# Causal attention by query tiles, with output projection and second layer norm inside the core

### What does this kernel compute?

```python
def attn(x, Wq, Wk, Wv, Wproj, lq1, lk1, lq2, lk2):
    q = (x @ Wq.T).reshape(B, T, 2 * H, hd);  k = (x @ Wk.T).reshape(B, T, 2 * H, hd)
    v = (x @ Wv.T).reshape(B, T, H, 2 * hd)
    q = apply_rotary(rmsnorm(q), cos, sin);   k = apply_rotary(rmsnorm(k), cos, sin)
    scores = einsum('bhqd,bhkd->bhqk', q / sqrt(hd), k)
    attn = softmax(where(causal, scores, -inf)).reshape(B, H, 2, T, T)
    lam = exp(sum(lq1 * lk1)) - exp(sum(lq2 * lk2)) + LAMBDA_INIT
    attn = attn[:, :, 0] - lam * attn[:, :, 1]
    out = layernorm(einsum('bhqk,bhkd->bhqd', attn, v)) * (1.0 - LAMBDA_INIT)
    return out.reshape(B, T, C) @ Wproj.T
# ffn: a router picks 4 of 16 heads for each batch entry; full attention over them, head width 64
x = x + 0.5 * ffn(layernorm(x));  x = x + attn(layernorm(x));  x = x + 0.5 * ffn(layernorm(x))
```

### What does the change do?

The core goes by two query tiles at a time, (7, 8), (15, 0), (14, 1), ... (9, 6), and takes all 8 head pairs of those two. Keys are turned from SBUF into reg_a during the projections and stay there for all heads; values stay in big_b in rows of 1040 columns. As soon as all heads of a tile are normalised, it is turned, and its output projection runs in quarters of 256 columns, each in one of the three score buffers, placed between two query tiles, with a lag of 12 places; the residual add, second layer norm and its transposes follow inside the core. Statistics of that layer norm go by batch-norm statistics on VectorE, no longer by squares on ScalarE. The second ffn reads the turned tiles where they were put, in one or two matmuls for 512 columns. The diff, cut:

```diff
+QT_PAIRS = [(7, 8)] + [(15 - i, i) for i in range(7)]
+QT_ORDER = [qt for two in QT_PAIRS for qt in two]
+CORE_TILES = [(d, p, side) for d in range(NH) for p in range(NH) for side in range(2)]
+CORE_BLOCKS = [(i, kt) for i, (d, p, side) in enumerate(CORE_TILES) for kt in range(QT_PAIRS[d][side] + 1)]
-QT_ORDER = [qt for i in range(NT // 2) for qt in (i, NT - 1 - i)]
-CORE_BLOCKS = [(p, qt, kt) for p in range(NH) for qt in QT_ORDER for kt in range(qt + 1)]
+VALUE_LOADS = [(0, 0), (0, 3), (0, 7), (1, 12)]
+QUARTERS = 4 * NT
+OUT_LAG = 12
+def quarter_before(i):
+    d, p, side = CORE_TILES[i]
+    e = NH * d + p - OUT_LAG
+    return e if side == 0 and e >= 0 else None
+CORE_RING = [("scores", 0), ("scores", 1), ("scores", 2)]
+for _n in range(0, CORE_GROUPS, 2):
+    CORE_RING += [("scores", _m) for _m in (_n + 3, _n + 4) if _m < CORE_GROUPS]
+    CORE_RING += [("out", quarter_before(_i)) for _m in (_n - 1, _n) for _i in tiles_from(_m)
+                  if quarter_before(_i) is not None]
...
+def core_buffer(k, kind, n):
+    return k.psc[CORE_AT[kind, n] % 3]
...
@@ pe_attn_out: from a stage of its own to one quarter
+def pe_attn_out(t, k, b, e):
+    o, quarter = e // 4, e % 4
+    core_released(t, k, b, CORE_AT["out", e])
...
+    for fc in range(NC):
+        i = t.matmul(core_buffer(k, "out", e)[:, 0:256], k.z_turned[o % 2][:, fc * 128:(fc + 1) * 128],
+                     k.wselg[:, fc * D + quarter * 256:fc * D + (quarter + 1) * 256], start=(fc == 0), stop=(fc == NC - 1))
+    i.then_inc(k.ao, 1)
-    for tt in range(NT):
-        if tt >= 2:
-            t.wait_ge(k.s_sum, 16 * b + tt - 1)
-        for fc in range(NC):
-            for half in range(2):
-                i = t.matmul(k.pb[2 * (tt % 2) + half], k.reg_a[:, fc * S + tt * 128:fc * S + (tt + 1) * 128],
-                             k.wselg[:, fc * D + half * 512:fc * D + (half + 1) * 512],
-                             start=(fc == 0), stop=(fc == NC - 1))
@@ pe_attn_core, attend(n): a quarter ahead of a pair's first tile
             if kt == 0:
...
+                e = quarter_before(m)
+                if e is not None:
+                    pe_attn_out(t, k, b, e)
+                if 128 * b + m >= 2:
+                    t.wait_ge(k.cf, 128 * b + m - 1)
+            if p == 0 and side == 0 and (d, kt) in VALUE_LOADS:
+                t.wait_ge(k.d_vl[VALUE_LOADS.index((d, kt))], 16 * (b + 1))
@@ pe_ffn_qkv, second ffn
+                for lo, hi in LN2_RUNS[qb]:
+                    i = t.matmul(k.pb[u % 4][:, (lo - 4 * qb) * 128:(hi - 4 * qb) * 128], wp, ln2_run(k, ch, lo, hi),
+                                 start=(ch == 0 and lo == 4 * qb), stop=(ch == NC - 1 and hi == 4 * qb + 4))
@@ act_attn_core
+        if n == 4:
+            s.wait_ge(k.ap_norm, 32 * (b + 1))
+        s.activation(out=k.p_core[n % 6], in_=core_buffer(k, "scores", n), func=AF.Exp, scale=0.125)._wait_ge(
+            k.cs, CORE_GROUPS * b + n + 1).then_inc(*c.on(k.ce))
+        d, at = n // PAIR_GROUPS, n % PAIR_GROUPS
+        if d >= 1 and at == 7:
+            rstd(d - 1)
+        if d >= 2 and at == 19:
+            act_rstd_log(s, k, c, L, (2 * d - 4, 2 * d - 2))
+        if d >= 2 and at == 21:
+            act_rstd_exp(s, k, c, L, (2 * d - 4, 2 * d - 2))
@@ dve_attn_core
+        v.tensor_scalar(o2, ob[:, 129:257], rd[:, 1:2], k.neglam_col, ALU.mult, ALU.mult)._wait_ge(k.c_rec, m + 1).then_inc(*c.on(k.c_t1))
+        v.scalar_tensor_tensor(z_head(i), ob[:, 0:128], rd[:, 0:1], o2, ALU.mult, ALU.add)._wait_ge(
+            k.c_t1, m + 1).then_inc(*c.on(k.cf))
-        v.tensor_scalar(rd[:, 1:2], rd[:, 1:2], k.neglam_col, None, ALU.mult)._wait_ge(
-            k.c_rec, m + 1).then_inc(*c.on(k.dve))
+    def between(d, p):
+        if quarter_before(16 * d + 2 * p) is not None:
+            add_quarter(quarter_before(16 * d + 2 * p))
+        if p == 0 and d >= 1:
+            statistics(16 * d - 1)
+            moments(d - 1)
+        if p == 2 and d >= 1:
+            normalise(d - 1, 0)
+        if p == 3 and d >= 2:
+            norm_stats(2 * (d - 2) + 1)
+        if p == 4 and d >= 1:
+            normalise(d - 1, 1)
+        if p in (5, 6) and d >= 2:
+            norm(2 * (d - 2) + p - 5)
+        if p == 7 and d >= 1:
+            norm_stats(2 * (d - 1))
+    for i, (d, p, side) in enumerate(CORE_TILES):
+        if side == 0:
+            between(d, p)
+        fixup(i)
@@ pool_attn: the values of all heads, in four loads
+    for i, (lo, hi) in enumerate([(0, 3), (3, 7), (7, 12), (12, 16)]):
+        if i == 0:
+            g.wait_ge(k.ap, 32 * b + 31)
+        if i == 2:
+            g.wait_ge(k.ap, 32 * b + 32)
...
+        g.dma_start(out=k.big_b.rearrange("p (t c) -> p t c", c=V_COLS)[:, lo:hi, 0:NH * 129], in_=vt[:, lo:hi, :]).then_inc(
+            k.d_vl[i], 16)
@@ sp_attn, for each tile of the projection: the keys, from SBUF
+        q.wait_ge(k.av, 16 * b + tt + 1)
+        q.dma_start_transpose(k.reg_a.rearrange("p (c t) -> p c t", c=NC)[:, :, tt * 128:(tt + 1) * 128],
+                              k.zstrip[:, (slot + 1) * 1024:(slot + 2) * 1024])._wait_ge(
+                                  k.ap_rope, 32 * b + 2 * tt + 2).then_inc(k.d_qk[slot + 1], 16)
+        if tt == NT - 2:
+            q.wait_ge(k.ap_norm, 32 * b + 30)
+            turn_queries(0, 0)
+            turn_queries(0, 1)
...
+    for d in range(1, NH + 1):
+        if d + 1 < NH:
+            q.wait_ge(k.ca, 128 * b + 16 * d)
+            turn_queries(d + 1, 0)
+            turn_queries(d + 1, 1)
+        turn_z(d - 1, 0)
+        turn_z(d - 1, 1)
+        if d >= 2:
+            for o in (2 * d - 4, 2 * d - 3):
+                turn_normed(q, k, 3 * b + 2, o)
```

More of the change, by code:

```diff
@@ L136, in __init__ @@
         st = self.stats
[L137 to L138 removed]
+        self.ln_mr, self.ln_lv, self.ln_r = (st[:, c0:c0 + 16] for c0 in (104, 120, 288))
         self.ln_bn = [st[:, 80:92], st[:, 92:104]]
@@ L172, in __init__ @@
                       [self.reg_a[:, i * 1024:(i + 1) * 1024] for i in range(6)])
+        self.q_turned = [self.qk_strm[:, i * 1024:(i + 1) * 1024] for i in range(4)]
+        self.z_tiles = [self.zstrip[:, i * 1024:(i + 1) * 1024] for i in range(4)]
+        self.z_turned = [self.qk_strm[:, 6144 + i * 1024:7168 + i * 1024] for i in range(2)]
+        self.p_core = [scr12[:, i * 1024:(i + 1) * 1024] for i in range(4)] + [
+            self.qk_strm[:, 4096 + i * 1024:5120 + i * 1024] for i in range(2)]
         a = nc.alloc_semaphore
@@ L188, in __init__ @@
         self.d_v = [a(f"d_v{i}") for i in range(2)]
-        self.d_qT = [a(f"d_qT{i}") for i in range(2)]
-        self.d_kT = [a(f"d_kT{i}") for i in range(2)]
-        self.d_vp = [a(f"d_vp{i}") for i in range(2)]
+        self.d_qT = [a(f"d_qT{i}") for i in range(4)]
+        self.d_vl = [a(f"d_vl{i}") for i in range(4)]
         self.d_zT = [a(f"d_zT{i}") for i in range(2)]
@@ L234, with tiles_from, group_blocks @@
 FFN_BLOCKS = [(hp, qt, kt) for qt in range(NT) for hp in range(2) for kt in range(NT)]
-QT_ORDER = [qt for i in range(NT // 2) for qt in (i, NT - 1 - i)]
-CORE_BLOCKS = [(p, qt, kt) for p in range(NH) for qt in QT_ORDER for kt in range(qt + 1)]
 FFN_GROUPS = len(FFN_BLOCKS) // GROUP
+QT_PAIRS = [(7, 8)] + [(15 - i, i) for i in range(7)]
+QT_ORDER = [qt for two in QT_PAIRS for qt in two]
+CORE_TILES = [(d, p, side) for d in range(NH) for p in range(NH) for side in range(2)]
+CORE_BLOCKS = [(i, kt) for i, (d, p, side) in enumerate(CORE_TILES) for kt in range(QT_PAIRS[d][side] + 1)]
 CORE_GROUPS = len(CORE_BLOCKS) // GROUP
+PAIR_GROUPS = CORE_GROUPS // NH
+VALUE_LOADS = [(0, 0), (0, 3), (0, 7), (1, 12)]
[5 more added lines that the diff above has]
+    return e if side == 0 and e >= 0 else None
+def tiles_from(n):
+    return [i for i, kt in group_blocks(CORE_BLOCKS, n) if kt == 0] if n >= 0 else []
+def group_blocks(blocks, n):
+    return blocks[n * GROUP:(n + 1) * GROUP]
+CORE_RING = [("scores", 0), ("scores", 1), ("scores", 2)]
[3 more added lines that the diff above has]
+                  if quarter_before(_i) is not None]
+CORE_RING += [("out", quarter_before(_i)) for _i in tiles_from(CORE_GROUPS - 1) if quarter_before(_i) is not None]
+LATE_QUARTERS = range(sum(kind == "out" for kind, _ in CORE_RING), QUARTERS)
+CORE_RING += [("out", _e) for _e in LATE_QUARTERS]
+CORE_AT = {e: i for i, e in enumerate(CORE_RING)}
 FFN_RING = [("scores", 0), ("scores", 1), ("scores", 2)]
@@ L255 @@
 TWOS = [(i, i + 2) for i in range(0, NT, 2)]
-LN_GROUPS = [g for b in range(NB) for g in (TWOS[:5] + ONES[10:] if b else ONES, TWOS, ONES)]
+LN_GROUPS = [g for b in range(NB) for g in (TWOS[:5] + ONES[10:] if b else ONES, TWOS, TWOS[:7] + ONES[14:])]
 def rstd_count(L, tt):
@@ L490, in scores @@
     def scores(n):
[L491 to L506, removed]
+        pw = core_buffer(k, "scores", n)
+        core_released(t, k, b, CORE_AT["scores", n])
+        for j, (m, kt) in enumerate(group_blocks(CORE_BLOCKS, n)):
```

(231 more changed lines are left out.)

198 lines of the change are left out of this document (88 added, 110 removed).

### What does the profiler show before the change?

How to read it: one execution, slowest core, us unless ns; L and a number is a source line. 1 busy time by engine, 2 the same in 40 slices (tenths; PEclk the granted TensorE clock), 3 DMA queues, 4 the chain that set the end, 5 groups by cost and what they waited for, 6 DMA issues and landing times.

```text
span 1975.4 us, 50029 instructions; the slowest of 8 cores (1941.0 to 1975.4 us)
## 1 busy us (share of the span) xinstructions
PE 1582.9 (80%) x20436; PEld 1001.0 (51%) x20436; DVE 1172.4 (59%) x3033; ACT 1264.4 (64%) x1624; POOL 287.1 (15%) x428
## 2 busy tenths in 40 slices
PE   3788899957888869688828788999488888778886
PEld 0265544426666644255514555444276666334664
DVE  3654578864666658453764356888356666584322
ACT  1149955538999954149910898555399999330896
POOL 2201000002333320201112010000033333002000
PEclk8799999988999989799968999999699999897998
DMA  9515522255225223304872264222724333332022
GB/s 218 91 18 89 99 67 81 81 111 88 51 55 77 45 45 61 57 3 134 185 142 32 50 101 74 81 81 81 139 34 67 65 55 46 49 71 32 29 85 84
DMA packets 298181, 150.85 MB, mean 76 GB/s; under 512 B 262052, under 2 KB 268212, under 8 KB 297960
## 3 DMA queue, kind: packets, MB, share of 16 engines
q1 hardware_dynamic: 266566, 88.39, 22.7%
q0 software_dynamic: 30336, 58.99, 14.4%
q10 hardware_dynamic: 1058, 0.27, 0.1%
HBM read 76.50 MB, written 42.01 MB: 60 GB/s over the span
## 4 chain that ended last, share of the span: by engine, by line
ACT 36%; PE 30%; DVE 19%; DMA 6%; issue 6%; another core or an unknown queue 2%; SPq 1%; POOL 0%; DVEq 0%; POOLq 0%; ACTq 0%
ACT big_b L732 12%; ACT reg_a L665 12%; PE ps L457 8%; ACT scr L665 7%; PE ps L524 6%; PE ps L353 5%; ACT pt L665 3%; PE ps L501 3%; PE ps L365 3%; DMA big_b<-vprod 2%; DVE vstrips L972 2%; DVE zstrip L1040 2%; DVE stats L965 2%; DVE scr L820 2%
## 5 line engine op out<-in xcount | busy, mean ns | idle before, releaser
L732 ACT ACTIVATE big_b<-ps 128x1024 bf16<-128x1024 f32 x544 | 504.8, 1062 | 79.0 <-PE ps L501 79.0
L524 PE MATMUL ps<-vstrips,big_b 128*128 128x129 bf16 x4352 | 316.1, 221 | 70.2 <-DVE big_b L1061 68.8
L524 PEld LDWEIGHTS ps<-vstrips,big_b 128*128 128x128 bf16 x4352 | 254.3, 98 | 113.5 <-issue 85.5
L404 PE MATMUL ps<-qk_strm 64*128 64x128 bf16 x4096 | 196.4, 220 | 88.5 <-ACT reg_a L665 40.0
L665 ACT ACTIVATE reg_a<-ps 128x1024 bf16<-128x1024 f32 x256 | 236.4, 1131 | 4.3 <-PE ps L404 4.3
L501 PE MATMUL ps<-qk_strm 64*128 64x128 bf16 x4352 | 186.4, 220 | 61.1 <-DMA qk_strm<-khat_d 50.3
L1155 POOL TENSOR_TENSOR big_b<-big_b,tri_bf 128x256 bf16<-128x256 bf16 x256 | 172.4, 676 | 418.8 <-ACT big_b L732 418.8
L457 PE MATMUL ps<-big_b,reg_a 128*128 128x512 bf16 x1024 | 226.5, 379 | 3.0 <-DVE zstrip L903 3.0
L404 PEld LDWEIGHTS ps<-qk_strm 64*128 64x128 bf16 x4096 | 124.0, 95 | 153.9 <-issue 143.2
L1049 DVE RECIPROCAL stats<-ps 128x2 f32<-128x2 f32 x256 | 42.6, 166 | 230.2 <-PE ps L524 229.9
L501 PEld LDWEIGHTS ps<-qk_strm 64*128 64x128 bf16 x4352 | 124.4, 95 | 105.9 <-issue 51.4
(11 more groups left out here) (139 smaller groups left out, 2324.4 us busy)
## 6 DMA issues: line engine op xcount, KB each, us to landing
x_res<-x POOLq DMA_DIRECT2D x32, 512.0 KB, 5.1
y<-x_res POOLq DMA_DIRECT2D x32, 512.0 KB, 4.1
vhat_d<-vprod SPq DMA_DIRECT2D x32, 258.0 KB, 3.7
vstrips<-vhat_d SPq DMA_DIRECT2D x16, 516.0 KB, 5.9
qhat_d<-zstrip SPq DMA_DIRECT2D x32, 256.0 KB, 2.1
khat_d<-zstrip SPq DMA_DIRECT2D x32, 256.0 KB, 2.3
big_b<-attn_wqT POOLq DMA_DIRECT2D x16, 256.0 KB, 5.0
big_b<-attn_wkT POOLq DMA_DIRECT2D x16, 256.0 KB, 5.0
```

What stands on the lines that cost most here:

```text
L404: i = t.matmul(pw[:, hi * 512 + j * 128:hi * 512 + (j + 1) * 128], k.ksel[hi * 64:(hi + 1) * 64, hp * S + kt * 128:hp * S + (kt + 1) * 128 ...
L524: i = t.matmul(k.pb[o % 2][:, hi * 129:(hi + 1) * 129], pslot(k, n)[:, c0:c0 + 128], k.vstrips[:, v0:v0 + 129], start=(kt == 0 and hi == 0 ...
L732: s.activation(out=pslot(k, n), in_=k.psc[n % 3], func=AF.Exp, scale=0.125)._wait_ge(k.cs, CORE_GROUPS * b + n + 1).then_inc(*c.on(k.ce))
```

### What were the times without the change?

| what | before |
|---|---|
| time, median of 3 runs | 1986.2 us (1968.46 to 1993.84) |
| profiled execution, its own time | 1977.01 us |
| its span on the slowest core (of 1941.0 to 1975.4 us) | 1975.4 us |
| PE busy | 1582.9 us, 80% |
| ACT busy | 1264.4 us, 64% |
| DVE busy | 1172.4 us, 59% |
| POOL busy | 287.1 us, 15% |
| largest shares of the chain that ended last | ACT 36%, PE 30%, DVE 19%, DMA 6%, issue 6% |

### Faster or slower?

The edit saved 5.1% of the run time.

The median, of four runs each, went from 1990.02 to 1880.0 us; the ratio of the times is 0.9493, with a 95% interval of 0.9349 to 0.9637: 5.1% faster. The profiled execution took 1873.0 us, its span on the slowest core is 1871.3 us (before: 1977.01 and 1975.4).

A forecast was written before the change was run, and what follows sets the result against it. The prediction took ScalarE to pace the old core, busy 191.69 of 204 us, with little to do around it. Its terms, 146 + 24 - 50 - 16 = 104 us less, gave about 1880 us, range 1840 to 1925.

The forecast's parts named there:

- A stage of 65 us and 8 us ahead of it go: Behind the core: output projection and layer norm, 65 us, and last normalisation with transpose, 8 us, vanish; 146 us over two batches.
- a tail of 25 us comes: After the core: last normalisation, transpose, last quarters and two tiles' norm cannot be hidden; 25 us a batch, 50 in all.
- The core starts 12 us earlier: Ahead of the core: keys turned during projections remove most of 18.5 us; value loads remain, so 12 a batch, 24 in all.
- The core grows from 34 to 35 us a pair of query tiles: In the core: the work moved inside makes a pair take 35 us instead of 34, 16 us more over sixteen pairs.
- a bound from above: In the core: PE's 36.0 us for a tile pair was called an upper bound, part being pipelined matmuls at ACT's beat.
- ScalarE's exp group of 1062 ns sets the beat of the old core: In the old core: ScalarE, busy 191.69 of 204 us, sets the pace with exp groups of 1062 ns.
- the quarters fill waits for VectorE's release of a bank: In the core: quarters partly fill waits for a bank's release, so a pair is taken at 35 us.
- The rival, each quarter stopping the exp stream for its own 0.9 us: In the core's score buffers: 128 quarters each stop exp 0.9 us, 115 us go back, near 1979 us; within 2%: 0.08.

### Why was the prediction right, and where its sum was not?

The main cause, outright: the output projection and the second layer norm no longer have a stage of their own. From the last fix-up of a tile (VectorE's division and subtraction) to the router's first matmul it was 78.3 and 78.9 us (first and second batch) and became 27.4 and 25.9. With the same new order and early keys, but projection and norm put behind the core again, the profiled execution took 1963.74 us, against 1977.01 before and 1873.0 with the change. With the norm alone behind the core it took 1937.77 us, so both parts of the stage count.

These two differences overstate the hiding, since the norm put back is slower than the old one: VectorE does its statistics, and the stretch behind the core was 98.1 us with both put back. With a stage as short as the old one that kernel would take about 1925 us, an estimate. By it about half of the 104 us is the hidden stage, less what it costs the core; the other half is the earlier start and a core that is faster by itself.

The predicted time, 1880 us, is the measured median. Term by term, per batch:

- A stage of 65 us and 8 us ahead of it go, and a tail of 25 us comes: 48 us less. Measured 51 and 53. The tail of 25 us was drawn from the old rows for normalising, transposing and the mean; 27.4 and 25.9 us were found, in a stretch that also holds the last moments.
- The core starts 12 us earlier: measured 11 and 9. But keeping the keys late costs far more than these: with the keys turned from DRAM only when all were written, the profiled execution took 1941.66 us, 69 us more than with the change. Head pair by head pair the old core needed one eighth of the keys to begin; by query tiles it waits for all heads of nine tiles, which took 36.00 us to issue. So early turning is less a gain of its own than the condition for most of the gain.
- The core grows from 34 to 35 us a pair of query tiles, 8 us a batch: this is the step that failed. It grew by 14 us, six pairs taking 36.2 us each. The prediction called PE's 36.0 us for a pair "a bound from above"; it is none, since it counts only TensorE's work and the pair takes more. Two errors stood against each other. The new core without quarters of the projection is faster than the old one, 33.2 us a pair instead of 34.0; whether by the order, by keys and values that stay in SBUF or by the shorter fix-up (1.07 us instead of 1.46), no run tells apart. And quarters and norm in the core cost 3.0 us a pair, not 1: with a matmul and an add of two columns left of each quarter, the pair still took 34.8 us, with one of its eight matmuls 35.1, with the norm taken out 36.0. So the price is first the place among three score buffers (about 1.5 us), then the matmuls (1.1 us for seven of eight), hardly VectorE.
- That ScalarE's exp group of 1062 ns sets the beat of the old core was a misreading: 34 groups would take 36.1 us, and a pair took 34.0. The records overlap; 504.8 us of busy time over 544 groups are 0.93 us each, 31.6 us a pair. Without quarters some pairs came near that, at 31.7 us.
- That the quarters fill waits for VectorE's release of a bank was right: in six pairs these waits were 25.3 us with no quarters in the core and 3.8 with them.
- The rival, each quarter stopping the exp stream for its own 0.9 us, had the right buffer and the wrong size. With the norm behind the core in both, the core of the first batch took 281.6 us with quarters and 259.0 without, and 52 of them run in it: 0.43 us each.

The three small errors (3 and 5 us too little credited to the stage, 1 to 3 too much to the start, 6 too little charged to the core) nearly cancel, and some 1 to 5 us came off the stretch from the router to the second ffn's first exp, which lay between 65 and 72 us in these runs whatever the kernel. The agreement to the microsecond is luck; the signs of the terms and the size of the largest are not.

What stays open: how a pair would run with whole quarters in a buffer of their own. Both accumulator banks have 254 of their 512 columns free, and a quarter needs 256; it was not tried. Nor was it told apart whether the place costs because the scores have one buffer less, or because TensorE, in order, waits for the quarter's buffer. The shares above also depend on the order in which work is taken out.

### What carries over to other kernels?

A stage that leaves the pacing engine idle can be cut into pieces and put into the stage that this engine paces, if the loop order lets its inputs be finished early. Look first at what the new order needs to have complete at its start. Sum the busy time that the second-busiest engine will have: here TensorE went from 172.59 to 205.35 us in six pairs and took over the pace. Charge each piece also for the buffer it borrows: here the place in a ring of three score buffers cost about as much (1.5 us a pair) as the work done in it. And when a stage is put back to price its hiding, compare its length with the old one first: here it came back 20 us longer.

### What did the runs show of the hardware?

Where the keys were turned late, nine tiles of 256 KB from DRAM took 36.00 us to issue, 2.36 MB or 66 GB/s, while the loads of values and projection weights ran beside them (DMA share 1.07 between 438.00 and 483.36 us). The next seven took 9.53 us, 193 GB/s. Turned one by one from SBUF during the projections, in the changed kernel, an issue took 1.2 us at the median. The Trainium skill, "DMA: Bandwidth & Descriptors", section "Latency and other measured facts", gives 261 GB/s for a DMA transpose with a non-contiguous middle dimension. By it the nine would take 9 us, an estimate; this stretch took four times as long, and the seven behind it come nearer. That the loads beside them slow the nine is the likely reading; no run leaves the loads out.

The tile pairs are not alike. With all quarters behind the core, the pair (15, 0) took 35.9 us, (14, 1) 34.5, (13, 2) 33.0 and (12, 3) 31.7, with the same 34 exp groups in each. The lopsided pairs, in which a tile of one or two blocks ends right after the long one, are the slow ones: TensorE waits 8.1 us for VectorE's release of a bank in (15, 0) and 2.9 us in (12, 3).
